# Layer 0 of a two-layer graph attention kernel computed by columns, with one turned mask

**Profiler page.** One profiled execution on the slowest core, in us unless ns is written; L12 is line 12 of the kernel. 1 busy time (PEld: TensorE's weight loads), 2 busy tenths in 40 slices (PEclk: granted clock), 3 DMA queues, 4 the chain that ended last, 5 costly groups with the idle time before them and its releaser, 6 DMA issues.

```text
span 508.7 us, 9571 instructions
## 1 busy us (share of the span) xinstructions
PE 453.5 (89%) x3355; PEld 407.5 (80%) x3397; DVE 380.3 (75%) x1066; ACT 319.6 (63%) x494; POOL 301.4 (59%) x254
## 2 busy tenths in 40 slices
PE   1797798689999999999999999999999999969673
PEld 0586687579888889898998889988988899969572
DVE  5354354569669996898969987899689975898892
ACT  3346464656578665886588656866688656756532
POOL 4255254437667686657767667758665864654350
PEclk9999899979999999999999999999999999998798
DMA  8657287456545773456634776547664372101011
GB/s 242 156 128 183 63 208 145 116 85 152 132 118 124 131 191 75 124 125 156 177 91 106 157 166 114 122 120 195 95 125 126 104 144 23 23 11 32 0 43 46
DMA packets 94644, 59.46 MB, mean 117 GB/s; under 512 B 69888, under 2 KB 86400, under 8 KB 94592
## 3 DMA queue, kind: packets, MB, share of 16 engines
q1 hardware_dynamic: 94592, 58.80, 50.3%
HBM read 37.82 MB, written 4.19 MB: 83 GB/s over the span
## 4 chain that ended last, share of the span: by engine, by line
PE 41%; issue 27%; DVE 16%; POOL 9%; ACT 4%; DMA 2%; SPq 0%; DVEq 0%; POOLq 0%
PE ps_agg L991 12%; PE ps_turn L940 8%; PE ps_mask L980 5%; PE ps_mix L980 5%; POOL hw_scaled L416 4%; DVE n L683 3%; PE ps_score L964 2%; PE ps_score L962 2%; PE ps_score L963 2%; POOL rstd L396 2%; DVE x L672 2%; PE ps_score L967 2%; DVE ah_lo L612 2%; PE ps_turn L1009 2%; DMA x_sb<-in_x_dram 2%
## 5 line engine op out<-in xcount | busy, mean ns | idle before, releaser
L391 POOL TENSOR_SCALAR no_edge<-adj_in 128x1024 bf16<-128x1024 int32 x64 | 75.5, 1180 | 131.9 <-ACT z L475 130.7
L991 PE MATMUL ps_agg<-hw_scaled,n 128*128 128x128 f32 x1024 | 129.5, 282 | 14.9 <-POOL hw_scaled L416 10.8
L991 PEld LDWEIGHTS ps_agg<-hw_scaled,n 128*128 128x128 f32 x1024 | 123.3, 197 | 17.2 <-issue 12.1
L662 DVE CUSTOM_DVE_ANT_0 z<-ps_score,z 128x1024 f32<-128x1024 f32 x57 | 69.5, 1219 | 71.5 <-issue 70.8
L416 POOL TENSOR_SCALAR hw_scaled<-hw,rinv 128x128 f32<-128x128 f32 x64 | 96.6, 1509 | 23.2 <-DVE rinv L703 22.1
L487 ACT ACTIVATE n<-n,low 128x1024 f32<-128x1024 f32 x64 | 73.6, 1150 | 47.9 <-DVE low L694 47.0
L475 ACT ACTIVATE z<-ps_score 128x1024 f32<-128x1024 f32 x57 | 58.5, 1026 | 57.2 <-PE ps_score L967 57.2
L694 DVE CUSTOM_DVE_ANT_0 n<-mask_t,n 128x1024 f32<-128x1024 bf16 x64 | 94.0, 1469 | 0.0
L406 POOL TENSOR_SCALAR z<-z,top 128x1024 f32<-128x1024 f32 x64 | 75.3, 1177 | 19.3 <-DVE top L662 18.2
L683 DVE SCALAR_TENSOR_TENSOR n<-s,s,s_fifth 128x1024 f32<-128x1024 f32 x64 | 85.1, 1330 | 1.2 <-issue 1.2
L481 ACT ACTIVATE prob_t<-ps_turn 128x1024 f32<-128x1024 f32 x64 | 65.3, 1020 | 23.9 <-PE ps_turn L940 23.9
(11 more groups left out here) (93 smaller groups left out, 523.3 us busy)
## 6 DMA issues: line engine op xcount, KB each, us to landing
adj_in<-in_adj_dram SPq DMA_DIRECT2D x64, 512.0 KB, 3.8
out_dram<-elu_sum SPq DMA_DIRECT2D x16, 256.0 KB, 3.4
x_sb<-in_x_dram SPq DMA_DIRECT2D x7, 512.0 KB, 5.1
mask_t<-no_edge SPq DMA_TRANSPOSE x64, 4.4
x_sb<-in_x_dram SPq DMA_DIRECT2D x2, 256.0 KB, 3.0
a_rel<-in_L_gnn_a_dram SPq DMA_DIRECT2D x4, 0.5 KB, 4.2
w_wide<-in_L_gnn_W_dram SPq DMA_DIRECT2D x1, 64.0 KB, 5.4
a_pair<-in_L_gnn_a_dram SPq DMA_DIRECT2D x2, 0.5 KB, 5.0
```

Of the source, the lines that this page charges most:

```text
L391: pool.tensor_scalar(no_edge[m % EDGE_RING][:, :], adj_in[m % ADJ_RING][:, :], -1.0, FAR, ALU.add, ALU.mult).then_inc(mask_ready, 1)
L662: nc.vector.tensor_tensor_reduce(out=z[m % Z_RING][:, :], in0=scores_bank(m)[:, :], in1=z[m % Z_RING][:, :], scale=1.0, scalar=-3e38, op0= ...
L991: ins = nc.tensor.matmul(ps_agg[:, c * P:(c + 1) * P], n1[v % N1_RING][:, c * P:(c + 1) * P], hw_scaled[v % 4][:, :], start=(u == 0 and c ...
```

**Starting point.**

| | us |
|---|---|
| time, median of 3 runs (lowest, highest) | 512.23 (510.84, 513.15) |
| time of the profiled execution | 510.55 |
| its span | 508.7 |
| TensorE busy (share) | 453.5 (89%) |
| VectorE busy | 380.3 (75%) |
| ScalarE busy | 319.6 (63%) |
| GpSimd busy | 301.4 (59%) |
| DMA share of q1 | 50.3% |
| ReLU of the first and of the last tile of layer 0 starts at | 18.8 and 441.9 |
| adjacency load, 512 KB, issue to landing | 3.8 |
| mask transpose, issue to landing | 4.4 |

**Reference program.**

```python
e_0 = leaky_relu(einsum('bid,bjd->bij', h * a_0[:, 0], h), 0.2)     # symmetric in i and j
scores = where(adj == 1, e_0, -9e15)                                # (adj holds 0 and 1 here)
x = x + einsum('bij,bjd->bid', softmax(scores, axis=-1), h)         # layer 0
hw = h1 @ W; s1 = hw @ a1; s2 = hw @ a2
att = where(adj > 0, leaky_relu(s1[:, :, None] + s2[:, None, :], 0.2), -9e15)
x = x + elu(einsum('bij,bjo->bio', softmax(att, axis=1), hw))       # layer 1
```

**Modification.** Layer 0 computes its scores by columns: the tile of z has j on its partitions and all i along its row, which is the layout in which mixing wants its stationary operand, so y isn't turned. The sums of all 1024 rows grow in three PSUM banks over the 8 tiles of a graph, with a column of ones for the denominators. The shift of the softmax is one number per graph, from the first tile's maximum, and a floor 140 below it stands for rows without an edge. The adjacency is loaded by column blocks (pieces of 128 values), its mask is turned by DMA, and the one turned mask serves both layers; the lag of layer 1 is 16 slots. ScalarE scales hw and the sums of layer 0 and evicts the aggregate; GpSimd keeps the mask and adds the residual.

```diff
-LAG = 14
+SHIFT, LOW_LIMIT = 70.0, 134.0
+LAG = 16
...
-FILL = LAG
-MASK_AHEAD = 2
-ADJ_RING, EDGE_RING, Z_RING, PT_RING, N1_RING = 3, 4, 3, 2, 4
+FILL = LAG + AGG_BEHIND
+MASK_AHEAD = 3
+ADJ_RING, EDGE_RING, Z_RING, N1_RING, X_RING = 3, 3, 5, 4, 3
+MASK_RING = LAG + MASK_AHEAD + 2
...
-                sp.dma_start(adj_in[m % ADJ_RING][:, :], adj_v[b, t]).then_inc(adj_loaded[m % ADJ_RING], 16)
+                sp.dma_start(adj_in[m % ADJ_RING][:, :].rearrange("p (t j) -> p t j", j=P),
+                             adj_c[b, u]).then_inc(adj_loaded[m % ADJ_RING], 16)
...
-            def below_top(m):
-
-                b, t = divmod(m, T)
-                pool.wait_ge(z_ready, m + 1)
-                pool.tensor_scalar(z[m % Z_RING][:, :], z[m % Z_RING][:, :], -1.0, top0[:, m:m + 1],
-                                   ALU.mult, ALU.add).then_inc(y0_ready, 1)
-            def scale_hw(v):
...
+            def add_sums(b):
+                pool.wait_ge(sums_taken, 3 * (b + 1))
+                after(pool, y_ready, 2 * (b - 2))
+                pool.tensor_tensor(x1[b % 3][:, :, :], mixed[:, :, :], x_sb[b % X_RING][:, :, :],
+                                   ALU.add).then_inc(x1_ready, 1)
...
             def exp0(m):
-                act.wait_ge(turn_done, TURNED["y", m])
-                after(act, mix_done, m - PT_RING + 1)
-                nc.scalar.activation(prob_t[m % PT_RING][:, :], ps_turn[:, :], ACT.Exp,
-                                     scale=-1.0).then_inc(prob_ready, 1)
+                b = m // T
+                act.wait_ge(less_top0_ready, b + 1)
+                act.wait_ge(leaky0_step, leaky_of(m))
+                nc.scalar.activation(z[m % Z_RING][:, :], z[m % Z_RING][:, :], ACT.Exp,
+                                     bias=less_top0[:, b:b + 1]).then_inc(prob_ready, 1)
...
+            def scale_hw(v):
+                b, u = divmod(v, T)
+                act.wait_ge(rinv1_ready, v + 1)
+                after(act, agg_done, 2 * (v - 3))
+                nc.scalar.activation(hw_scaled[v % 4][:, :], hw[b % 2][:, u, 0:D], ACT.Copy,
+                                     scale=rinv1[:, v % 2:v % 2 + 1]).then_inc(scaled_ready, 1)
...
+            def take_sums(b):
+                after(act, x1_ready, b)
+                for k, blocks in enumerate(SUM_BLOCKS):
+                    act.wait_ge(rinv0_ready, 3 * b + k + 1)
+                    for c in blocks:
+                        ins = nc.scalar.activation(mixed[:, c, :], sums(c)[:, 0:D], ACT.Copy,
+                                                   scale=rinv0[:, T * b + c:T * b + c + 1])
+                    ins.then_inc(sums_taken, 1)
+            def take_agg(b):
...
+                nc.scalar.activation(elu_sum[:, :, :], ps_agg[:, :], ACT.Copy).then_inc(agg_taken, 1)
...
+            def leaky0(m):
...
+                else:
+                    nc.vector.scalar_tensor_tensor(z_, bank, floor0[:, b:b + 1], z_,
+                                                   ALU.max, ALU.add).then_inc(leaky0_step, 1)
...
             def scores(m):
...
-                pe.wait_ge(mask_ready, m + 1)
+                pe.wait_ge(mask_turned[m % EDGE_RING], 16 * (m // EDGE_RING + 1))
                 for c in range(0, N, BANK):
                     ins = nc.tensor.matmul(scores_bank(m)[:, c:c + BANK], ident_bf[:, :],
-                                           no_edge[m % EDGE_RING][:, c:c + BANK], start=False, stop=True)
+                                           mask_of(m)[:, c:c + BANK], start=False, stop=True)
                 ins.then_inc(scores_done, 1)
-            def turn_y(m):
-                pe.wait_ge(y0_ready, m + 1)
-                turn(("y", m), lambda c: z[m % Z_RING][:, c * P:(c + 1) * P])
             def mix(m):
+
                 b, t = divmod(m, T)
                 pe.wait_ge(prob_ready, m + 1)
-                after(pe, x1_ready, m - 1)
                 for c in range(T):
-                    ins = nc.tensor.matmul(mix_banks[m % 2][:, 0:D + 1], prob_t[m % PT_RING][:, c * P:(c + 1) * P],
-                                           h[b % 2][:, c, :], start=(c == 0), stop=(c == T - 1))
+                    if t == 0 and c % 3 == 0 and b:
+                        pe.wait_ge(sums_taken, 3 * (b - 1) + c // 3 + 1)
+                    ins = nc.tensor.matmul(sums(c), z[m % Z_RING][:, c * P:(c + 1) * P], h[b % 2][:, t, :],
+                                           start=(t == 0 and c % 3 == 0), stop=(t == T - 1), skip_group_check=True)
                 ins.then_inc(mix_done, 1)
```

More of the change, by code:

```diff
@@ L51, in graph_at, with before_at, rounds_at, taken_of @@
     return b if rest == 0 and 0 <= b < B else None
[L54 to L83, removed]
+def before_at(n, slot):
+    b = graph_at(n, slot)
+    return 1 if SECOND[slot] == n else None if b == 1 else b
+def rounds_at(n, place):
+    found = []
+    for what, (slot, at) in ROUND_SLOTS.items():
+        b = graph_at(n, slot)
+        if what in ("h0a", "h0b"):
+            b = 1 if SECOND[what] == n else None if b == 1 else b or None
+        if at == place and b is not None:
+            found.append((what, b))
+    return found
+ROUNDS = [("h0a", 0), ("h0b", 0)] + [r for n_ in range(SLOTS) for place_ in range(2) for r in rounds_at(n_, place_)]
+LEAKY_STEPS = T + 1
+def taken_of(m):
+    b, t = divmod(m, T)
+    return LEAKY_STEPS * b + (t + 2 if t else 1)
+def leaky_of(m):
+    b, t = divmod(m, T)
+    return LEAKY_STEPS * b + t + 2
+def done(what, b):
+    return ROUNDS.index((what, b)) + 1
 def after(engine, sem, value):
@@ L128, in gat_kernel @@
         z = [sb(f"z{i}", [P, N]) for i in range(Z_RING)]
-        prob_t = [sb(f"prob_t{i}", [P, N]) for i in range(PT_RING)]
-        top0 = sb("top0", [P, G])
+        top_first = sb("top_first", [P, B])
+        top0 = sb("top0", [P, B])
+        floor0 = sb("floor0", [P, B])
+        less_top0 = sb("less_top0", [P, B])
         rinv0 = sb("rinv0", [P, G])
+        mixed = sb("mixed", [P, T, D])
         stats = [sb(f"stats{i}", [P, T, 6]) for i in range(2)]
@@ L172, in gat_kernel @@
         x_first = [sem(f"x_first{i}") for i in range(2)]
-        x_loaded = [sem(f"x_loaded{i}") for i in range(2)]
+        x_loaded = [sem(f"x_loaded{i}") for i in range(X_RING)]
         adj_loaded = [sem(f"adj_loaded{i}") for i in range(ADJ_RING)]
@@ L319, in _ @@
                 sp.dma_start(a_rel[:, k:k + 1], a_k).then_inc(weights_loaded, 16)
+            for m in range(MASK_AHEAD):
+                turn_mask(m)
+                load_adj(ADJ_RING + m)
             load_x(1)
             for n in range(SLOTS):
[L323 to L326, removed]
+                if n + MASK_AHEAD < G:
+                    turn_mask(n + MASK_AHEAD)
                 if n + MASK_AHEAD + ADJ_RING < G:
                     load_adj(n + MASK_AHEAD + ADJ_RING)
[L329 to L333, removed]
+                if n == 2:
+                    load_x(2)
+                b = graph_at(n, ADD_SLOT + 1)
+                if b is not None and b + X_RING < B:
+                    load_x(b + X_RING)
                 b = graph_at(n, OUT_SLOT) if n + 1 < SLOTS else B - 1
@@ L423, in _ @@
             for n in range(SLOTS):
[L424 to L428, removed]
+                if n + MASK_AHEAD < G:
+                    mask(n + MASK_AHEAD)
+                b = graph_at(n, ADD_SLOT)
+                if b is not None:
+                    add_sums(b)
+                b = graph_at(n, SHIFT1_SLOT)
+                if b is not None:
+                    inverse_deviation(1, slice(0, T), b + 1)
+                b = before_at(n, SHIFT0_SLOT)
                 if b:
                     inverse_deviation(0, slice(0, T), b + 2)
[L431 to L439, removed]
             def general():
@@ L494, in _ @@
                 turned_h0(0, half)
[L495 to L501, removed]
-                nc.scalar.activation(hw[b % 2][:, HW_TURN:T, :], mix_banks[1][:, HW_COLS:3 * HW_COLS],
-                                     ACT.Copy).then_inc(hw_tail_taken, 1)
@@ new lines, in take_sums @@
+            def take_sums(b):
[7 more added lines that the diff above has]
+            def take_agg(b):
+                for half in range(2):
+                    after(act, out_stored[half], 16 * b)
+                act.wait_ge(agg_done, 2 * T * (b + 1))
+                nc.scalar.activation(elu_sum[:, :, :], ps_agg[:, :], ACT.Copy).then_inc(agg_taken, 1)
@@ new lines, in exp_elu @@
+            def exp_elu(b):
+                act.wait_ge(agg_taken, b + 1)
+                after(act, y_ready, 2 * b)
+                for half in range(2):
+                    tiles = slice(half * HALF_T, (half + 1) * HALF_T)
+                    nc.scalar.activation(elu_exp[:, tiles, :], elu_sum[:, tiles, :],
+                                         ACT.Relu, scale=-1.0).then_inc(elu_neg_ready, 1)
+                for half in range(2):
+                    tiles = slice(half * HALF_T, (half + 1) * HALF_T)
```

(140 more changed lines are left out.)

360 lines of the change are left out of this document (163 added, 197 removed).

**Forecast.** ScalarE 6.0, TensorE 5.8 and VectorE 5.5 us, waiting for each other, bound a tile at 6.25 us. First tile 19 plus 3 us, filling 75, loaded 300, tail 52, ending 6: span 455, with 2 us and joint losses 460 us (443 to 486).

**Outcome.** New time over old: 0.985, so faster.

The changed kernel takes 504.64 us (median of four runs, 504.19 to 504.95) against 511.7 us for the kernel before on the same chip: a ratio of 0.985 with a 95% interval of 0.982 to 0.989. It is 1.5% faster, where 10% was forecast. The profiled execution has a span of 502.4 us.

The account below looks back on a forecast made before the run.

Parts of the forecast that it names:

- with ScalarE at 6.0, TensorE at 5.8 and VectorE at 5.5, in order and waiting for each other, I expect 6.25 us per tile: Where both layers run: per-tile busy times of three engines in us, giving 6.25 us per tile.
- Forty-eight tiles at 6.25 us: The loaded stage, after sixteen filling tiles: 48 tiles at 6.25 us give 300 us.
- The base of that average: Window 200 to 300 us before the change: fifteen tiles pass, so TensorE costs 6.67 us per tile and ScalarE 4.9.
- What comes free is not all had, because ScalarE takes over work: ScalarE gets scaling of hw, eight scaled evictions per graph and the aggregate's copy, rising from 4.9 to about 6.0 us per tile.
- The tail: After the loaded tiles: 18 short steps bounded by VectorE's passes of 1.34 and 1.54 us, about 52 us, plus 6 us ending.
- The filling: Start of the kernel: sixteen tiles at 4.7 us (75 us) replace fourteen at 5.2.
- the wait for a turned mask: At the start: the first score tile comes about 3 us later than 19 us.
- The way to the other side: DMA engines saturate or ScalarE's order makes TensorE wait: 7.4 us per tile, near 519 us; slower given 0.06.

Follow-up runs that it names:

- the best experiment: Changed kernel with ELU activations three slots later, normalisations halved over two slots, second half of h transposes one slot later, scaling of hw last up to slot 63: 491.63 us.

**Why the prediction was wrong.**

**The main cause.** The change made room on TensorE, and the time went where ScalarE's list is crowded. Each graph still took 53 to 57 us where both layers run (before: 55 to 56). In six of its eight slots a score tile now takes 6.0 to 6.2 us on average, but in the two where ScalarE normalises the next graph, does the ELU activations, normalises for layer 1 and evicts h, it takes 10.0 and 9.4 us, 19.4 together, where the last graph, with no next graph to prepare, takes 13.3. Over the seven steps of that last graph a tile takes 6.1 us, which is less than the 6.25 forecast. The second long step took 9.44 us in four graphs, with TensorE's granted clock at 1.00, 0.82, 0.66 and 1.00, so TensorE doesn't set it. With only the 2.1 us of ELU activations moved three slots later the 19.4 became 17.2 and the kernel took 496.0 us instead of 504.6, with ScalarE as busy as before. With all this work spread and the scaling of hw at the end of its slot, where ScalarE doesn't wait for VectorE's reciprocal ahead of its normalisations, it took 491.6 us. These are 13.0 of the 44.6 us by which the forecast of 460 was missed; the rest is read from the traces.

**The step that failed: "with ScalarE at 6.0, TensorE at 5.8 and VectorE at 5.5, in order and waiting for each other, I expect 6.25 us per tile".** The averages were roughly fair: ScalarE was busy 83.4 of 100 us. An average per tile is the wrong number for a list with bursts. Forty-eight tiles at 6.25 us were to give 300 us; from the ReLU of tile 16 to that of tile 63 it took 319.3 us for 47 steps, 325.8 with one more of 6.5. Five graphs whose two slots take 17.7 to 19.4 us instead of the last one's 13.3 are 29 us more (4.4 and four times 6.2), which is more than the 25.8 missing. As the last graph also has less work in those slots, this bounds the cost from above. By its profile the best experiment won back 8.6 us of it between these two tiles, with 3.2 more ahead of them and 0.8 behind. The 8.6 are a lower bound, as that kernel lost 1.4 to 3 us per graph elsewhere. Its tiles still took 6.6 us on average.

The base of that average was also read too short. Not fifteen but 14.4 tiles pass in the 100 us that it was taken from: before, 47 steps took 325.7 us, 6.93 each. TensorE's 98.56 us are then 6.85 per tile and without the transposes 5.98, not 5.8, and ScalarE's 73.6 are 5.1, not 4.9. In a whole graph of the kernel after ScalarE was busy 5.75 us per tile, VectorE 5.4, and TensorE 6.1 to 6.4, part of it at its lower clock. So TensorE was the fullest of the three and not ScalarE, and 6.25 left next to nothing above it. That clock explains little of the miss: the step from the fifth tile of a graph to the sixth took 6.06 and 5.49 us in two graphs at 0.78 and 0.97, and 4.88 and 4.86 in two others at 1.00.

**"What comes free is not all had, because ScalarE takes over work"** was right in direction, with prices somewhat high: a scaling takes 0.41 us (0.48 was taken), an eviction of the sums 0.27 us each back to back, eight in 2.18 us (0.48 was taken), the copy of the aggregate 1.08 us per graph. What was missing is that the scaling is also a rendezvous with VectorE. Giving it back to GpSimd took 22 us of ScalarE's busy time away and made the kernel 17.7 us slower, in part because it held up GpSimd's addition. That total work alone wasn't the limit is shown by the 8.7 us won with ScalarE's work unchanged.

**The tail: "18 short steps bounded by VectorE's two passes, about 52 us, with 6 us of ending".** From where the loaded tiles were to end (425.9 us) it took 76.5 us and not 58. The last seventeen exponentials of layer 1 start between 424.8 and 488.3 us, so a step takes 3.97 us and not the 2.9 that two passes of VectorE would give. Steps of 2.7 us are there, but only where layer 1 runs alone; while the last graph's normalisation, its transposes and products are still in hand they are 3.4 to 6.1 us. The chain of waits shows it, and the window beside it TensorE's clock, 0.83 of 2.4 GHz on average in these 20 us:

```profile
443.31 2.79 ACT h_l L489 x7
446.10 0.29 ACT hw_scaled L517
...
449.23 3.41 PE ps_agg L1104 x16
```

```profile
440.00:460.00 20.00, 13.47 (x89) 12.63 (x90) 14.23 (x30) 13.16 (x30) 2.74 (x2) 0.83 0.00 0
```

The sixteen products of an aggregation took 3.41 us there and 1.80 in the loaded stage. Two more slots of lag at 3.97 us are 8 us, half of the 16.2 by which this tail is longer than the old one, whose last fourteen steps took 3.54 us. The ending is 14.1 us from the start of the last exponential instead of 12.5, with a new copy of 1.02 us. No run varied the tail, so its parts are read from the traces only.

**The filling** was forecast to reach tile 16 at 97 us and reached it at 100.2. Two errors partly cancel in that: the first ReLU wasn't late at all, at 19.1 us instead of the 22 that the wait for a turned mask was priced at, and the sixteen tiles took 5.07 us each and not 4.7. The three misses, 3.2, 25.8 and 18.5 us, make, but for rounding, the whole of 47.4 us between a span of 455 and of 502.4.

**The way to the other side**, saturated DMA engines or ScalarE's order making TensorE wait, was half right: ScalarE's order did, though at 6.8 us per tile on average and not 7.4. (The 519 us given for it don't come out either: 48 tiles at 7.4 us in the same sum make 515.) The DMA engines did not bind where both layers run. Their share from 200 to 300 us was 0.56 with pieces of 512 bytes, 0.57 before, and an adjacency load landed in 4.6 us instead of 3.8. In the second crowded step of a graph it was 0.97, but TensorE waited only 0.3 us in all for a turned mask between 100 and 420 us, and the chain of waits through that step has no DMA in it.

**What to carry to other kernels.**

When work moves to an engine that has room on average, lay its list out slot by slot: what it does between two instructions that others wait for must fit into the slot, and bulk work such as normalisations belongs where that stretch is short. An instruction that waits for another engine should stand behind the work that doesn't, but no later than its own reader allows: both halves of this rule cost several us here. A longer lag is paid in the tail at the real price of its slots, which still carry the last items' preparation, not at the price of the cleanest one.

**What the runs showed of the hardware.**

VectorE's masked minimum over 128x1024 elements (two SBUF inputs) has more than one price. From 100 to 440 us its median fell from 1571 ns to 1224 ns with the same instruction. The lines of the two kernels, before and then after (min/median/max in ns):

```profile
L694 DVE CUSTOM_DVE_ANT_0 n<-mask_t,n x49: 1219/1571/1952, 102.9 to 438.7; 128x1024 f32<-128x1024 bf16 x49
```

```profile
L777 DVE CUSTOM_DVE_ANT_0 n<-mask_t,n x51: 1218/1224/2204, 105.0 to 436.0; 128x1024 f32<-128x1024 bf16 x51
```

GpSimd was busy 59% of the span before and 25% after. The longest one after stands across GpSimd's addition of 128x1024 elements, which ran from 430.40 to 432.75 us:

```profile
430.40 2.35 POOL L443 TENSOR_TENSOR x<-mixed,x_sb 128x1024 f32<-128x1024 f32 x1 [29.18 <-ACT mixed L537]
```

```profile
431.63 2.20 DVE L777 CUSTOM_DVE_ANT_0 n<-mask_t,n 128x1024 f32<-128x1024 bf16 x1
```

It took 0.98 us more than the median, and GpSimd had 1.12 us left when it started. In the Trainium skill, "SBUF — State Buffer", section "Who interferes with whom", a VectorE instruction with two SBUF inputs contends with a GpSimd instruction that reads SBUF, for a port pair that only one of them holds at a time. The trace agrees with that within 0.2 us here; no run isolated it.

Several waits of TensorE were followed by a stretch at its lower clock, 1.2 GHz. With the ELU activations, the normalisations and the second half of the transposes of h spread and the scaling still in the middle of ScalarE's list, TensorE idled 3.68 us until 236.66 us, and the window behind that shows a granted clock of 0.56; sixteen products of an aggregation then took 3.62 us instead of 1.95:

```profile
236.00:243.00 7.00, 6.34 (x34) 6.35 (x34) 5.20 (x7) 5.36 (x10) 2.09 (x2) 0.56 1.03 257
```

So a wait could cost twice: in the step that has it, and in the one behind it, if TensorE is full there. With the scaling in the middle a step that TensorE filled took 8.35 us at a granted clock of 0.80, and with the scaling last 6.44 us at 1.00. In the second of the two crowded steps of a graph, which TensorE doesn't set, the clock cost nothing (9.44 us at 1.00, 0.82 and 0.66).

GpSimd's scaling of 128x128 elements had a median of 1642 ns when put back, longer than its mask over 128x1024 elements at 1043 ns in the same kernel, while ScalarE's took 402 ns. Most of that isn't the price of the operation. GpSimd's scaling and VectorE's masked minimum of the same kernel:

```profile
217.61 0.60 POOL L452 TENSOR_SCALAR hw_scaled<-hw,rinv 128x128 f32<-128x128 f32 x1 [3.31 <-DVE rinv L786]
224.59 1.64 POOL L452 TENSOR_SCALAR hw_scaled<-hw,rinv 128x128 f32<-128x128 f32 x1 [4.71 <-DVE rinv L786]
```

```profile
218.91 2.05 DVE L777 CUSTOM_DVE_ANT_0 n<-mask_t,n 128x1024 f32<-128x1024 bf16 x1
224.60 1.25 DVE L777 CUSTOM_DVE_ANT_0 n<-mask_t,n 128x1024 f32<-128x1024 bf16 x1
```

The scaling took 0.60 us where no masked minimum ran beside it. In each of the scalings that took 1.59 us or more one started within 0.21 us of it; in three of the short ones, of 0.60 or 0.61 us, one started 0.27 to 0.35 us in. The scaling waits for a reciprocal that stands just ahead of the minimum in VectorE's list, so they met nearly every time. In the kernel before, where the scaling took 1557 ns by its median and 600 at its shortest, the masked minimum ran beside 55 of the 60 long ones.
